# An adaLN block on eight cores: weight loads released by an earlier row tile, a low part of the query weights later, two modulation columns together, a new order at the end of unit 6

## The diff under test

The weights are released by SA's first row tile instead of its third. VectorE makes the second low part of the query weights after `v_los(1)` instead of between two pairs of projection parts. TensorE makes GB's columns together with SB's after unit 2's first PV, instead of ahead of the second transposes, and VectorE takes both there; CB's columns wait for the gate step that SB's waited for before. At the end of unit 6 the high parts of the second norm's output come after the weights' last high part and lower half on ScalarE, and after the join on VectorE. In the second norm VectorE negates the mean, GpSimd's chain is one operation shorter, and `group_look(0)` stands inside `moments(0)`.

```diff
@@ sync
-            sp.wait_ge(mod_row_loaded[SA][2], 16)
+            sp.wait_ge(mod_row_loaded[SA][0], 16)
@@ tensor, unit
-                if u == 2:
-                    pe.wait_ge(pj_done, 8)
-                    mod_columns(GB, PJ, 0)
                 if u == 3:
                     pe.wait_ge(mod_col, 3)
+                    pe.wait_ge(gate_step, 7)
                     mod_columns(CB, PJ, 0)
...
                 if u == 2:
-                    pe.wait_ge(gate_step, 7)
+                    pe.wait_ge(pj_done, 8)
+                    mod_columns(GB, PJ, 0)
                     mod_columns(SB, PJ, 1)
@@ scalar
             modulate2(0)
-            second_hi(0)
             weights_hi(6, 1, 1)
             lower_half(6, 0)
+            second_hi(0)
@@ vector, take_columns, moments
-                dve.wait_ge(mod_mm, {GA: 3, GB: 4, SB: 5, CB: 6}[kind])
+                dve.wait_ge(mod_mm, {GA: 3, GB: 5, SB: 5, CB: 6}[kind])
...
+                if half == 0:
+                    group_look(0)
+                ts = slice(2 * half, 2 * half + 2)
+                dve.wait_ge(aggr2_done, 2 * half + 2)
+                dve.tensor_scalar(neg_mean[:, ts], mv[:, ts, 0], -1.0, None, ALU.mult).then_inc(mean_negated, 1)
@@ vector
             proj_lo(1, 0)
-            split_lo(0, 1)
             proj_lo(0, 1)
...
             v_los(1)
+            split_lo(0, 1)
             split_lo(1, 1)
...
-                    take_columns(GB)
...
                 if u == 2:
+                    take_columns(GB)
                     take_columns(SB)
...
-            group_look(0)
             row_maxima(7, 1)
...
             weights_lo(6, 1, 1)
+            join_halves(6, 0)
             second_hi(0)
-            join_halves(6, 0)
@@ gpsimd, second_norm
-                pool.tensor_tensor(newt[:, ts], mv[:, ts, 0], rstd[:, ts], ALU.mult).then_inc(ln2_step, 1)
-                pool.wait_ge(ln2_step, n + 7)
-                pool.tensor_scalar(shift[:, ts], newt[:, ts], -1.0, 1.0, ALU.mult, ALU.mult)\
-                    .then_inc(shift2_done, 1)
+                pool.wait_ge(mean_negated, half + 1)
+                pool.tensor_tensor(shift[:, ts], neg_mean[:, ts], rstd[:, ts], ALU.mult).then_inc(shift2_done, 1)
```

More of the change, by code:

```diff
@@ L112, in adaln_block @@
         newt = sb("newt", [P, ST])
+        neg_mean = sb("neg_mean", [P, ST])
         shift = sb("shift", [P, ST])
@@ L266, in adaln_block @@
         aggr2_done = sem("aggr2_done")
+        mean_negated = sem("mean_negated")
         shift2_done = sem("shift2_done")
@@ L1500, in second_norm @@
             def second_norm(half):
-                ts, n = slice(2 * half, 2 * half + 2), 7 * half
+                ts, n = slice(2 * half, 2 * half + 2), 6 * half
                 pool.wait_ge(aggr2_done, 2 * half + 2)
```

## The program it belongs to

```python
mod = (_silu(L0_c) @ L0_wmod).reshape(8, 6, 1, -1)
sa, ca, ga, sb, cb, gb = (mod[:, i] for i in range(6))
ga = (2 * (ga >= 0) - 1) * jnp.maximum(jnp.abs(ga), 0.25)      # gb likewise
h = _layernorm(x) * (1 + ca) + sa
x = x + ga * attention(h)      # 8 heads of 64, q, k, v, o each 512 x 512 with a bias
h = _layernorm(x) * (1 + cb) + sb
x = x + gb * ffn(h)            # silu(h @ Wg) * (h @ Wu) @ Wd, hidden 1408, int32 weights less 128, scaled
```

## Baseline

| | before |
|---|---|
| median of 3 runs (lowest to highest) | 200.81 us (200.39 to 201.92) |
| the profiled execution: its own time, span of the slowest core | 200.45 us, 198.7 us |
| spans of the 8 cores | 196.4 to 198.7 us |
| busy in the span: TensorE, VectorE, ScalarE, GpSimd | 182.5, 119.2, 109.6, 123.2 us |
| moved by DMA | 21.76 MB, mean 110 GB/s |
| chain that ended last, by engine | PE 55%, ACT 14%, DMA 9%, POOL 7%, DVE 6%, issue 4% |

### Its profile

One profiled execution on the slowest core, in us unless ns is written; L12 is line 12 of the kernel. 1 busy time (PEld: TensorE's weight loads), 2 busy tenths in 40 slices (PEclk: granted clock), 3 DMA queues, 4 the chain that ended last, 5 costly groups with the idle time before them and its releaser, 6 DMA issues.

```text
span 198.7 us, 3169 instructions; the slowest of 8 cores (196.4 to 198.7 us)
## 1 busy us (share of the span) xinstructions
PE 182.5 (92%) x1167; PEld 156.5 (79%) x1167; DVE 119.2 (60%) x217; ACT 109.6 (55%) x226; POOL 123.2 (62%) x165
## 2 busy tenths in 40 slices
PE   6998899499999997999999778999999999999991
PEld 6987687276888785977777468997999889999880
DVE  1676992745476698795898985545566313445212
ACT  3052562347298979699697996595246203444200
POOL 1022299157989858598778799689985724434220
PEclk9999999759999999999999999999999999999999
DMA  5999999893074004993432410000000011000011
GB/s 88 259 307 318 299 305 325 210 327 110 2 196 122 3 0 110 254 315 116 158 84 78 104 54 5 0 0 2 3 0 0 0 56 53 0 3 0 0 56 59
DMA packets 9586, 21.76 MB, mean 110 GB/s; under 512 B 864, under 2 KB 2912, under 8 KB 9568
## 3 DMA queue, kind: packets, MB, share of 16 engines
q1 hardware_dynamic: 9568, 21.52, 36.8%
HBM read 20.47 MB, written 1.05 MB: 108 GB/s over the span
## 4 chain that ended last, share of the span: by engine, by line
PE 55%; ACT 14%; DMA 9%; POOL 7%; DVE 6%; issue 4%; SPq 2%; DVEq 0%; ACTq 0%; POOLq 0%
PE banks L631 18%; DMA wmod_stage<-wmod 9%; PE banks L651 5%; PE banks L650 5%; PE banks L545 5%; PE banks L501 5%; ACT pr L835 5%; ACT square_out L868 4%; PE banks L462 4%; POOL wmod_stage L1446 3%; PE banks L515 3%; ACT pt_hi L841 3%; PE banks L563 3%; PE banks L478 2%; DVE pt_lo L1128 2%
## 5 line engine op out<-in xcount | busy, mean ns | idle before, releaser
L1416 POOL TENSOR_SCALAR pr<-pr,rinv 128x512 f32<-128x512 f32 x32 | 24.2, 769 | 10.3 <-DVE rinv L1120 10.3
L631 PE MATMUL banks<-h_hi,w_ff 128*128 128x256 f32 x176 | 28.3, 283 | 0.0
L631 PE MATMUL banks<-h_lo,w_ff 128*128 128x256 f32 x176 | 28.3, 283 | 0.0
L1546 POOL TENSOR_TENSOR g_lo<-g,g_hi 128x256 fp32r<-128x256 f32 x22 | 16.4, 751 | 16.2 <-ACT g_hi L910 16.1
L835 ACT ACTIVATE pr<-banks,negmax 128x512 f32<-128x512 f32 x32 | 22.0, 690 | 7.1 <-DVE negmax L1115 7.0
L1128 DVE TENSOR_TENSOR pt_lo<-banks,pt_hi 128x512 fp32r<-128x512 f32 x32 | 21.4, 685 | 7.3 <-ACT pt_hi L841 7.2
L631 PEld LDWEIGHTS banks<-h_hi,w_ff 128*128 128x128 f32 x176 | 24.4, 192 | 0.2
L631 PEld LDWEIGHTS banks<-h_lo,w_ff 128*128 128x128 f32 x176 | 24.3, 192 | 0.0
L1228 DVE SCALAR_TENSOR_TENSOR a_sb<-tanh_sb,banks 128x256 f32<-128x256 f32 x22 | 9.2, 420 | 21.0 <-ACT tanh_sb L904 21.0
L841 ACT ACTIVATE pt_hi<-banks 128x512 fp32r<-128x512 f32 x32 | 18.8, 597 | 5.4 <-PE banks L515 5.2
L1115 DVE TENSOR_REDUCE negmax<-banks 128x2 f32<-128x1024 f32 x16 | 19.2, 1217 | 2.0 <-PE banks L501 1.8
(11 more groups left out here) (139 smaller groups left out, 385.6 us busy)
## 6 DMA issues: line engine op xcount, KB each, us to landing
w_raw<-w_ffn SPq DMA_DIRECT2D x11, 768.0 KB, 7.8
wmod_stage<-wmod SPq DMA_DIRECT2D x4, 1024.0 KB, 15.4
wmod_stage<-wmod SPq DMA_DIRECT2D x8, 256.0 KB, 7.8
xr<-x SPq DMA_DIRECT2D x4, 256.0 KB, 4.6
w_stage<-w_q SPq DMA_DIRECT2D x2, 512.0 KB, 10.0
w_stage<-w_k SPq DMA_DIRECT2D x2, 512.0 KB, 10.3
w_stage<-w_v SPq DMA_DIRECT2D x2, 512.0 KB, 12.2
w_stage<-w_o SPq DMA_DIRECT2D x2, 512.0 KB, 9.5
```

What stands on the lines that cost most here:

```text
L631: mm = pe.matmul(bank[:, j * HALF:(j + 1) * HALF], lhs, rhs, start=(n == 0), stop=(n == KT * parts - 1))
L1416: pool.tensor_scalar(row_, row_, rinv[:, u % 2, n:n + 1], 1.0, ALU.mult, ALU.mult)\
```

## Forecast, written ahead of the run

TensorE was taken to bound the kernel from the feed-forward part on, shifting with earlier gains: 2.7 + 0.6 + 0.7 less 0.3 is 3.7 us, giving 197.1 us, range 195.6 to 199.4 us.

## On the chip

The kernel now needs 2.4% less time.

The changed kernel takes 195.95 us (median of 4 runs, 195.74 to 199.92) beside 201.05 us before (median of 4 runs): a ratio of 0.976, interval 0.973 to 0.979. Medians are over all runs, ratios over those that were not slow: in a slow run some cores take several us longer, whatever the kernel, as in one run here (199.92 us) and, further down, in two of the four with the low part put back (202.27 and 202.83 us). The profiled execution has a span of 194.2 us on its slowest core (cores 191.7 to 194.2 us).

A forecast was written before the change was run, and what follows sets the result against it.

The forecast's parts named there:

- The hole of 2.7 us goes: Before the first scores: with the query weights' second low part moved, about 2.7 us of TensorE's 2.68 us hole goes.
- The earlier weight loads give little: Weight loads around the old wait: some 0.5 us of transfer won, on a chain that no longer holds the scores.
- The rows of SA keep their place in the queue: DMA loads: SA's and CA's rows are not delayed by the earlier weights if the queue is served in order.
- the slower rival: SA's and CA's rows up to 3.0 us late, moved low part adds 1.2 us: about 202.3 us; chance of slower 0.05.
- Unit 2 gives 0.6 us: GB's columns moved behind PV: TensorE's 1.45 us wait goes, the columns stay; 0.6 us counted, as ScalarE is loaded.
- The end of unit 6 gives 0.7 us: Casts of 1.11 us no longer ahead of the join, for which TensorE waits 0.76 us: 0.7 us counted.
- The shorter norm chain brings nearly nothing: Second norm: the shortened chain was expected to gain nearly nothing and got no term in the sum.
- 0.3 us lost for the moved low part: VectorE: the moved 1.23 us falls among its later waits and costs at most a few tenths, 0.3 us counted.

The follow-up runs named there:

- the first comparison: The changed kernel against the kernel before, four runs each: 195.95 us beside 201.05 us, ratio 0.976.
- the first two groups of runs: Follow-ups on two chips, beside 201.85 us and 200.35 us before; the low part moved alone took 199.65 us on the first and 199.22 us on the second.
- the second run of the whole change: The changed kernel, unaltered, timed again on another chip against the kernel before: 197.79 us beside 200.35 us, ratio 0.987.
- the third group: On one chip beside 201.47 us before: the low part moved alone, 197.26 us, and the same with GpSimd's sum waiting for the value-weight splits, 196.34 us.

## Review

### Why the prediction was right on the total, and where its steps failed

The forecast was 197.1 us in a range of 195.6 to 199.4 us, faster by more than 1%; measured were 195.95 us for 201.05, 5.1 us less where 3.7 us were forecast. That the total came out inside the range is in part luck: a term of up to 2.9 us was left out, and most of the 1.3 us counted for unit 2 and the end of unit 6 did not come. The main cause is one line: the second low part of the query weights no longer stands ahead of the low parts that the first scores need. On a chip with the clock of the first comparison that line alone took 197.26 us for 201.47, 4.2 us less; on two chips with a lower clock it gave 2.2 us and 1.1 us, the latter not clear of noise. With that line alone put back into the changed kernel the hole came back on all 8 cores and the low clock behind it on six; that kernel's four times, 199.81 to 202.83 us beside 201.85, do not price the rest of the change.

- **The hole of 2.7 us goes: right.** From the first projections to the first scores the time fell from 17.0 to 14.2 us on core 2.
- **What was left out of the sum: the clock behind the hole.** On 7 of 8 cores of the kernel before, TensorE's granted clock fell to 0.50, 1.2 GHz, behind the hole, and the next stretch, to unit 0's transposes, took 16.7 to 16.9 us on five of them and 15.3 us on two, for 14.0 after. One core kept its clock through a like hole and needed 13.8 us there. With transposes put into the hole the fall went away (13.9 to 14.5 us), though that kernel's time stayed at 201.84 us for 201.85, as the scores came some 0.8 us later and the clock fell elsewhere. This term of up to 2.9 us was to be read ahead of time from the clock line of the page, which showed 7 and 5 in just these slices. The Trainium skill says in "TensorE: Matmul & The Clock Gate", Part 1, that the throttled clock is the default state and that activity releases it; the trace agrees, with 0.50 behind the idle 2.7 us and 1.00 where the scores follow without idling, but for the one core that idled 2.77 us and kept 1.00.
- **"The earlier weight loads give little": failed, though it does not show in the trace before.** Once the hole is gone, VectorE's split of the value weights is next on the path, and it races GpSimd's sum of the gate rows. Where the sum starts first, the split takes 3.2 to 3.4 us for 1.2, a new hole of 1.5 to 2.6 us opens ahead of the values, and that core's scores come 1.7 to 3.6 us late; on five of these nine cores the clock fell to 0.50 behind the new hole. This hit 9 of 48 cores with the weights released late and none of 32 with them released early; one such core sets the time of all. On one chip the low part alone took 199.22 us and with the early release 197.58 us; on another, with the late release but GpSimd's sum made to wait for the split, it took 196.34 us for 197.26. In both pairs the intervals overlap, so the price of the race rests on these medians and on the traces. "Advanced Engine Details and Errata" of the Trainium skill, Miscellaneous Facts, GPSIMD Details, says that GpSimd shares a read and a write interface with VectorE and conflicts with VectorE instructions that have two inputs in the on-chip memory, as the split has; the traces agree, with the later starter stretched: the split to 3.42 us or the sum to 3.25 us.
- **The rows of SA keep their place in the queue: nearly.** VectorE waited 0.55 and 0.65 us for a later row of SA on two cores of the profile after, and 0.93 us for a later row of CA on a third, far from the 3.0 us by which the slower rival had these rows late.
- **Unit 2 gives 0.6 us: mis-sized, it gave some 0.4.** TensorE's wait of 1.45 us went, but units 0 to 3 took 39.80 us for 39.84. Next to a kernel with the low part and the release alone, on one chip, they took 0.25 to 0.4 us less on every core (39.75 us for 40.17 on core 4): the moved columns gave back what units 0 to 3 lost with the scores earlier. Behind the old wait the clock also fell to 0.50 on 6 of the 56 cores traced with it, at 1.6 us each, and on none of the 32 without it.
- **The end of unit 6 gives 0.7 us: mis-sized.** The stretch behind the second norm's turn fell by 1.0 us where the clock held, but the stretches on both sides of it grew by 0.36 and 0.35 us, and on 3 of 8 cores the clock fell there, so that it took 6.4 to 6.6 us, 0.3 to 0.5 us more than before. These cores were the slowest of the die or chip, and the time is theirs: a kernel with only the low part and the release took 197.58 us beside 197.79 for the whole change on the same chip.
- **The shorter norm chain brings nearly nothing: failed, it comes with a loss of 0.36 us.** The loss ahead of the turn is TensorE's wait there, 1.61 us for 1.24. As GpSimd is done with the norm earlier, its next scaling starts together with VectorE's normalisation, which then takes 0.97 us for 0.60. The wait is 1.60 to 1.63 us on all 32 cores traced with the shorter chain and 1.23 to 1.26 us on all 56 with the old one. The clock fell behind it on 12 of the 32, at 1.2 us or more each, and on 6 of the 56, where the stretch stayed at 6.1 to 6.2 us. No run put the chain back alone, so the cause of the longer wait is read from traces.
- **0.3 us lost for the moved low part: about right, somewhat low.** The stretch that holds it now took 14.0 us, beside 13.8 us on the one core of before that kept its clock; with the low part alone, at full clock, units 0 to 3 also took 40.2 us for 39.8.

The gain depends on the chip. On two chips that granted TensorE 0.81 in the projections of every kernel traced, the whole change gave 1.3% on one, and on the other the moved low part alone 1.2% and the whole change with the late release 1.5%, where the low part alone gave 2.0% at full clock. The wait for the low part hid that slow clock: with the wait the scores came 17.0 us behind the projections at either clock, without it 14.2 us at full clock and about 15.0 at 0.81, to which up to 1 us adds behind the scores.

Still open is why one hole brought the clock down and a like one did not, and how much of the small differences between the chips is more than this.

### What to carry to other kernels

A hole on TensorE is priced with the clock behind it: read the granted clock of the slices that follow and compare the cores, as one that kept its clock shows the time without the fall. When a wait is taken away, ask what stood just short of it: here a split on VectorE and a sum on GpSimd with no dependence on each other, whose order the landing of loads decides, differently on each core, while the slowest core sets the time. An explicit wait between the two removed the race without touching the loads. An engine made faster can start such a race too, as GpSimd's shorter chain seems to have done at the turn of the second norm.

### What the runs showed of the hardware that was not expected

- The kernel of before fell to a clock of 0.50 behind a hole of 2.6 to 3.0 us on 7 of 8 cores, and not on the eighth, whose hole was 2.77 us; on another chip holes of 1.6 to 1.9 us brought the same fall on six cores, and holes of 1.48 and 1.66 us did not on two. Even waits of 1.2 to 1.6 us were followed by it on some cores: 6 of 56 in unit 2, and 18 of 88 at the turn of the second norm.
- The chips of the first two groups of runs granted 0.81 of full speed for 5 to 15 us of the projections and values, with the cores of one die changing nearly together (cores 0 to 3 until about 44 us, cores 4 to 7 until about 37 us in the second run of the whole change); in the first comparison and in the third group no core did. "TensorE: Matmul & The Clock Gate" of the Trainium skill, Part 1, Seeing it yourself, tells of a limiter that takes a whole die to 13/16 of the clock; the 0.81 of these rows agrees with that figure.
- A VectorE operation with two on-chip inputs of 128 x 1024 and a GpSimd sum of 128 x 1024 did not share the time: whichever started second took its own 1.2 or 2.4 us and most of what the other still had to do (3.42 us behind a sum that had just begun, 3.25 us behind a split with 1.0 us to go).
